# An attention and mixture-of-experts kernel: transposes, own-row loads, gate matmuls, shared-expert groups and weight conversions placed anew

**Trace summary.** One profiled execution on the slowest core, in us unless ns is written; L12 is line 12 of the kernel. 1 busy time (PEld: TensorE's weight loads), 2 busy tenths in 40 slices (PEclk: granted clock), 3 DMA queues, 4 the chain that ended last, 5 costly groups with the idle time before them and its releaser, 6 DMA issues.

```text
span 1739.3 us, 25615 instructions; the slowest of 8 cores (1680.9 to 1739.3 us)
## 1 busy us (share of the span) xinstructions
PE 1425.5 (82%) x8335; PEld 713.6 (41%) x8335; DVE 735.4 (42%) x1280; ACT 657.1 (38%) x1046; POOL 392.2 (23%) x419
## 2 busy tenths in 40 slices
PE   3676787999999999666776985899989898997674
PEld 2333343444544544333443442444545454543231
DVE  6443454454645534344445800222222222223666
ACT  6554554654554533433432221333333332331010
POOL 1000000000000011100000423453435444444651
PEclk9888898999999999888887997999999999998897
DMA  9641827397766679999732139776686757666997
GB/s 217 164 109 61 146 73 146 98 141 144 134 130 120 121 97 146 159 169 168 177 92 70 25 47 271 275 225 229 186 281 234 226 167 216 217 194 208 326 394 280
DMA packets 90240, 299.34 MB, mean 172 GB/s; under 512 B 25920, under 2 KB 30272, under 8 KB 79360
## 3 DMA queue, kind: packets, MB, share of 16 engines
q0 software_dynamic: 55408, 176.15, 47.8%
q1 hardware_dynamic: 34704, 121.56, 20.4%
HBM read 483.89 MB, written 116.92 MB: 345 GB/s over the span
## 4 chain that ended last, share of the span: by engine, by line
PE 54%; DMA 30%; DVE 8%; issue 5%; ACT 2%; POOL 1%; SPq 0%; DVEq 0%; another core or an unknown queue 0%; ACTq 0%; POOLq 0%
DMA STG<-x_own 11%; PE PS_PV L864 10%; PE PS_SO L1238 7%; PE PS_SE L1238 6%; PE PS_PV L1255 6%; DMA OVB<-wup_d,WIDX 6%; PE PS_SO L838 5%; PE PS_SE L838 4%; DMA out<-OVB 4%; DMA ACC<-qk_img 3%; PE PS_T L787 2%; PE PS_SE L814 2%; DMA KV<-wdn_d,WIDX 2%; DMA STG<-x_seq 2%; PE PS_T L1212 1%
## 5 line engine op out<-in xcount | busy, mean ns | idle before, releaser
L864 PE MATMUL PS_PV<-KV,PTS 128*128 128x512 bf16 x608 | 155.3, 413 | 9.4 <-DVE ACC L628 9.4
L748 ACT COPY PTS<-PS_T 128x1024 bf16<-128x1024 bf16 (+1 forms) x88 | 85.2, 968 | 152.5 <-PE PS_T L851 152.5
L1307 ACT COPY PBF<-PS_T 128x1024 bf16<-128x1024 bf16 x79 | 80.0, 1012 | 135.2 <-PE PS_T L1212 135.2
L516 POOL DMA_DIRECT2D wup_d<-w_img x32 | 16.8, 525 | 482.2 <-PE PS_SO L838 358.0
L623 DVE SCALAR_TENSOR_TENSOR ACC<-ACC,SM,PS_PV 128x1024 f32<-128x1024 f32 x56 | 71.7, 1280 | 100.5 <-PE PS_PV L864 100.2
L864 PE MATMUL PS_PV<-VP,PTS 128*128 128x512 bf16 x480 | 110.5, 383 | 3.0 <-DVE ACC L623 2.0
L1340 DVE TENSOR_TENSOR STG<-STG,PS_SE 128x512 bf16<-128x512 f32 x40 | 27.5, 688 | 193.2 <-PE PS_SE L1238 193.2
L1352 DVE COPY Q<-PS_PV 128x512 f32<-128x512 f32 x79 | 54.7, 692 | 128.0 <-PE PS_PV L1255 120.4
L1255 PE MATMUL PS_PV<-KV,STG 128*128 128x512 bf16 x424 | 101.0, 381 | 6.9 <-DMA KV<-wdn_d,WIDX 5.4
L838 PE MATMUL PS_SO<-KV,Q 128*128 128x512 bf16 x432 | 102.5, 391 | 0.0
L864 PEld LDWEIGHTS PS_PV<-KV,PTS 128*128 128x128 bf16 x608 | 62.9, 106 | 86.5 <-issue 32.9
(11 more groups left out here) (219 smaller groups left out, 2852.9 us busy)
## 6 DMA issues: line engine op xcount, KB each, us to landing
y_d<-Q SPq DMA_DIRECT2D x79, 512.0 KB
wup_d<-w_img POOLq DMA_DIRECT2D x32, 1024.0 KB, 13.9
STG<-x_seq SPq DMA_DIRECT2D x46, 512.0 KB, 7.6
wdn_d<-w_img POOLq DMA_DIRECT2D x16, 1024.0 KB, 12.9
STG<-x_own SPq DMA_DIRECT2D x29, 512.0 KB, 5.8
ACC<-x_seq SPq DMA_DIRECT2D x18, 512.0 KB, 13.2
x_d<-ACC SPq DMA_DIRECT2D x16, 512.0 KB, 10.9
OVB<-x_d SPq DMA_DIRECT2D x16, 512.0 KB, 6.9
```

Source lines behind the costliest of these rows:

```text
L748: s.copy(pts(kind, i)[:, 0:w], PS_PT[:, 0:w]).then_inc(s_pts, 1)
L864: op = t.matmul(PS_PV[:, half * 512:(half + 1) * 512], src[:, kt * 128:(kt + 1) * 128], vslice(p, kt, half * 512, 512), start=(kt == 0), s ...
L1307: s.copy(lane2(XT, q, D), PXT).then_inc(s_xte, 1)
```

**Starting point.**

| | us |
|---|---|
| time before, median of 3 | 1735.89 |
| lowest, highest | 1730.04, 1861.02 |
| the profiled execution: its time | 1740.83 |
| its span (core 5, the slowest) | 1739.3 |
| spans of the 8 cores | 1680.9 to 1739.3 |
| PE, DVE, ACT, POOL busy | 1425.5 (82%), 735.4 (42%), 657.1 (38%), 392.2 (23%) |
| DMA packets | 299.34 MB, mean 172 GB/s |

**Task.**

```python
def attn(x, qk, ov):
    scores = einsum('bsd,de,bte->bst', x, qk, x) / 32
    attn = softmax(where(causal, scores, -inf))
    return einsum('bst,btd,de->bse', attn, x, ov)

def ffn(x, gate_w, w1, w2, w3, ws1, ws2, ws3):
    weights, indices = gate(x, gate_w)      # softmax of 16 logits, top 2 groups, top 4 experts
    c = zeros(T, 16).at[tokens, indices].add(weights)
    a = silu(einsum('td,edi->tei', x, w1)) * einsum('td,edi->tei', x, w3)   # inter 512
    y = einsum('tei,eid,te->td', a, w2, c)
    z = silu(x @ ws1) * (x @ ws3) @ ws2      # inter 1024
    return y + z

x = x + attn(layernorm(x), qk, ov)
x = x + ffn(layernorm(x), gate_w, w1, w2, w3, ws1, ws2, ws3)
```

**Modification.**

- In a unit, the first waiting transpose of rows now comes ahead of the probabilities' transpose and is copied by ScalarE; the second stays behind the `pv` product and is copied by VectorE. Rows loaded in one unit are transposed in the next.
- Own rows are loaded into ACC itself, as soon as `fin` has read the slot, two steps ahead of the residual; the second normalisation writes a buffer of its own (XNRM) and no longer waits for the store of x2.
- The gate takes 16 matmuls in place of 24: the first eight have 32 columns (both parts of the gate's weights), and a sum over pairs on VectorE adds the halves.
- The closing steps have a lag less, six drain steps in place of seven, and each drain step holds one shared group.
- Of the 48 conversions, 38 are due by the start of panel 0 (32 before), 6 in its 16 steps (16 before), and 4 beside the later shared groups.
- Shared outputs have eight buffers' worth of places; the last four are added to x2 after the first gathers are issued, and the order of `sh`, `z` and `token` is another.

```diff
     def unit(kind, i, n_load, n_tr, extra=()):
         if kind:
             out.append((kind, i))
         out.extend(e for e in extra if e[0] == "xh")
+        if ntr[0] < n_tr:
+            tr(False)
         pv = pend_pv.pop(0) if pend_pv else None
...
-        tr_to(n_tr)
+        while ntr[0] < n_tr:
+            tr(True)
...
     def phase(units, nprod, skip=0):
         u = len(units)
-        last = u - 1 - skip
+        room = u - 1 - skip
+        each = [0] * skip + [nprod // room + (k < nprod % room) for k in range(room)] + [0]
+        n = done
         for k, (kind, i) in enumerate(units):
-            want = done + max(0, min(nprod, -(-nprod * (k + 1 - skip) // last)))
-            unit(kind, i, want, done + nprod if k == u - 1 else want - 2)
-        return done + nprod
+            unit(kind, i, n + each[k], n)
+            n += each[k]
+        return n
...
-    for s in range(NSLOT + 7):
+    for s in range(NSLOT + NDRAIN):        # NDRAIN = 6
         extra = []
-        for kind, lag in (("norm2", 5), ("split", 6), ("xh", 7), ("xl", 7), ("fin", 2),
-                          ("ft", 3), ("ov", 4), ("ln2", 4), ("gate", 7)):
+        for kind, lag in (("norm2", 5), ("xh", 6), ("xl", 6), ("fin", 2), ("ft", 3), ("ov", 4),
+                          ("gate", 6), ("ln2", 4), ("split", 5)):
             if 0 <= s - lag < NSLOT:
                 extra.append((kind, s - lag))
-        unit("qk" if s < NSLOT else None, P0 + s, NSRC, NSRC, extra)
+        if s < NSLOT:
+            unit("qk", P0 + s, NSRC, NSRC, extra)
+        else:
+            unit("sh", s - NSLOT, NSRC, NSRC, extra)
     out.append(("escore", 0))
 
-    early = [("sh", i) for i in range(6)] + [("rank", 0)]
-    early += [("sh", 6), ("sh", 7), ("sh", 8), ("z", 0), ("sh", 9), ("z", 1), ("sh", 10),
-              ("z", 2), ("sh", 11), ("token", 0), ("z", 3)]
-    early += [("sh", i) for i in range(12, NEARLY)]
-    early += [("z", m) for m in range(4, 8)]
+    early = [("sh", i) for i in range(NDRAIN, 13)]
+    early += [("rank", 0), ("sh", 13), ("z", 0), ("sh", 14), ("z", 1), ("sh", 15), ("z", 2),
+              ("z", 3), ("z", 4), ("token", 0), ("z", 5), ("z", 6), ("z", 7)]
...
-            s.wait_ge(s_norm, NSRC)
-            s.dma_start(XOWN, x_own[0]).then_inc(s_xown, 16)
-            for m in range(NSLOT + 2):
-                if m < NSLOT:
+            for k in range(NSLOT + 3):
+                if k < NSLOT:
+                    s.wait_ge(s_fin, k + 1)
+                    s.dma_start(acc(k), x_own[k]).then_inc(s_xown[k % 4], 16)
...
+                m = k - 2
+                if 0 <= m < NSLOT:
                     s.wait_ge(s_res, m + 1)
-                    s.dma_start(x2_d[m], acc(m)).then_inc(s_x2[m % 2], 16)
-                    if m + 1 < NSLOT:
-                        s.dma_start(XOWN, x_own[m + 1]).then_inc(s_xown, 16)
...
+                    s.dma_start(x2_d[m], acc(m)).then_inc(s_x2[m % 4], 16)
...
-                    due = min(48, (i + max(0, i - P0)) * 48 // 84)
+                    due = i * 38 // P0 if i <= P0 else 38 + (i - P0) * 6 // 16
...
+                    if i >= 8 and nconv < 3 * NEXP:
+                        convert(nconv)
+                        nconv += 1
+                elif kind == "z" and i < 4:
+                    add_shared(g, i)
...
-                    v.tensor_add(acc(i), XOWN, score("ov", i)[:, :]).then_inc(s_res, 1)
+                    v.tensor_add(acc(i), acc(i), score("ov", i)[:, :]).then_inc(s_res, 1)
...
                 elif kind == "norm2":
-                    s.wait_ge(s_x2[i % 2], 16 * (i // 2 + 1))
-                    norm(NSRC + i, acc(i), acc(i))
+                    if i >= 1:
+                        s.wait_ge(s_split, 2 * i)
+                    norm(NSRC + i, XNRM, acc(i))
...
-                    for part in range(3):
-                        for dch in range(8):
-                            cols = slice(dch * 128, (dch + 1) * 128)
-                            lhs = lane2(XLOT, i, D)[:, cols] if part == 1 else accb(i)[:, cols]
-                            goff = 128 if part == 2 else 0
-                            op = t.matmul(PS_TF[:, 512:528], lhs, ...)
+                    for dch in range(8):
+                        t.matmul(PS_TF[:, 512:544], accb(i)[:, dch * 128:(dch + 1) * 128],
+                                 view(GW[:, dch * 16:(dch + 1) * 16], (128, 2), (1, 16)), ...)
+                    for dch in range(8):
+                        op = t.matmul(PS_TF[:, 512:528],
+                                      lane2(XLOT, i, D)[:, dch * 128:(dch + 1) * 128],
+                                      GW[:, dch * 16:(dch + 1) * 16], ...)
...
             rows(2)
             up(2)
             down(1)
+            for i in range(4, 8):
+                add_shared(g, i)
             for q in range(NTILE):
...
-            for i in range(4):
-                s.wait_ge(s_x2z[i], 16 * 2)
             rows_copy(0)
```

More of the change, by code:

```diff
@@ L31 @@
 NEARLY = 16
+NDRAIN = 6
 NSH = 32
@@ L81, in schedule @@
 def schedule():
-    out = []
+    out, by_vector = [], set()
     pend_pt, pend_pv = [], []
@@ L90, in load_to, with tr @@
             nload[0] += 1
[L92 to L95, removed]
+    def tr(vector):
+        out.append(("tr", ntr[0]))
+        if vector:
+            by_vector.add(out[-1])
+        ntr[0] += 1
     def unit(kind, i, n_load, n_tr, extra=()):
@@ L108, in unit @@
         load_to(n_load)
-        for e in extra:
-            if e[0] in ("norm2", "split"):
-                out.append(e)
+        out.extend(e for e in extra if e[0] == "norm2")
         if pv is not None:
@@ L116, in unit @@
             pend_pt.append(i)
-        tr_to(n_tr)
-        for e in extra:
-            if e[0] not in ("norm2", "split", "xh"):
-                out.append(e)
+        while ntr[0] < n_tr:
+            tr(True)
+        out.extend(e for e in extra if e[0] not in ("norm2", "xh"))
     for n in range(12):
         load_to(n + 1)
-        tr_to(n - 1)
+        while ntr[0] < n - 1:
+            tr(True)
     done = 12
@@ L161, in schedule @@
             out.append(("shx", e[1]))
-    return out
-STEPS = schedule()
+    return out, by_vector
+STEPS, TR_BY_VECTOR = schedule()
 def counts(*kinds):
@@ L181 @@
 N_PVZ = counts("pv", "z")
-BY_VECTOR = {u for u in N_TRB if u[0] in ("xl", "gate")
-             or (u[0] == "tr" and (u[1] < 20 or u[1] % 2 == 0))}
+BY_VECTOR = TR_BY_VECTOR | {u for u in N_TRB if u[0] in ("xl", "gate")}
 TRB_USE = {n: u for u, n in N_TRB.items()}
@@ L256, in build_program @@
         s_acc = sem("attention_acc_updated")
-        s_xown = sem("own_rows_loaded")
+        s_xown = [sem(f"own_rows{i}_loaded") for i in range(4)]
         s_rl = sem("row_sum_inverted")
@@ L272, in build_program @@
         s_xrow = [sem(f"xrow{i}_stored") for i in range(2)]
-        s_x2 = [sem(f"x2_{i}_stored") for i in range(2)]
+        s_x2 = [sem(f"x2_{i}_stored") for i in range(4)]
         s_cnt = sem("expert_counts_done")
@@ L362, in build_program @@
         GWF = ACC[:, 7 * D:7 * D + 128]
-        XOWN = STG[:, 0:D]
+        XNRM = STG[:, 0:D]
         XHI = STG[:, D:2 * D].bitcast(BF16)
@@ L387, in build_program @@
         PRANK, PTOK = PS_TF[:, 0:512], PS_TF[:, 512:1024]
-        ZB = [STG[:, 0:D], STG[:, D:2 * D], STG[:, 2 * D:3 * D], PBF[:, :].bitcast(F32)]
+        ZB = [STG[:, 0:D], STG[:, D:2 * D], STG[:, 2 * D:3 * D], XLOT[:, :].bitcast(F32),
+              STG[:, 2 * D:3 * D], XLOT[:, :].bitcast(F32), SILG, H3G]
         def stg(n):
@@ L446, in wait_copied, with wait_x2_stored @@
                 t.wait_ge(s_ca, TRB_COPIES[use])
+        def wait_x2_stored(eng, m):
+            eng.wait_ge(s_x2[m % 4], 16 * (m // 4 + 1))
         def wait_trb_free(t, kind, i):
@@ L481, in early_sync @@
                 s.dma_start(stg(n), src).then_inc(s_stg[stage_of(n)], 16)
-            s.wait_ge(s_norm, NSRC)
-            s.dma_start(XOWN, x_own[0]).then_inc(s_xown, 16)
-            for m in range(NSLOT + 2):
-                if m < NSLOT:
-                    s.wait_ge(s_res, m + 1)
-                    s.dma_start(x2_d[m], acc(m)).then_inc(s_x2[m % 2], 16)
-                    if m + 1 < NSLOT:
-                        s.dma_start(XOWN, x_own[m + 1]).then_inc(s_xown, 16)
[L490 to L497, removed]
+            for k in range(NSLOT + 3):
+                if k < NSLOT:
+                    s.wait_ge(s_fin, k + 1)
+                    s.dma_start(acc(k), x_own[k]).then_inc(s_xown[k % 4], 16)
+                if k == NSLOT - 1:
+                    s.wait_ge(s_qk, NSTEP)
+                    s.dma_start(TAB, tabd).then_inc(s_tab, 16)
+                m = k - 2
+                if 0 <= m < NSLOT:
+                    s.wait_ge(s_res, m + 1)
+                    s.dma_start(x2_d[m], acc(m)).then_inc(s_x2[m % 4], 16)
+                m = k - 3
+                if 0 <= m < NSLOT:
+                    s.wait_ge(s_split, 2 * m + 1)
```

(64 more changed lines are left out.)

**Estimate beforehand.** The prediction took DMA, mostly the software queue's weight conversions, to bound the closing steps. From 1736 us it took 55 (closing steps), 5 (drain) and 37 (tail), giving 1639; allowing for hidden waits it said 1644 us, between 1615 and 1678.

**Effect.** Faster: a run takes 6.9% less time than it did.

| | us |
|---|---|
| before, median | 1732.97 |
| after, median of 4 | 1615.9 |
| ratio, 95% interval | 0.9315 [0.9231, 0.9399] |
| profiled execution of after: its time, its span (core 5) | 1624.02, 1622.3 |
| spans of its 8 cores | 1570.0 to 1622.3 |

The change made the kernel about 119 us faster (6.85% of 1733, by the ratio). The forecast was a gain of 92 us, to 1644 us, in a range that began at 1615 us. Each median includes one execution that took over 100 us longer than the others (in that of after, the cores of one die had a granted clock of 0.84), and the ratio leaves these two out.

A forecast was written before the change was run, and what follows sets the result against it.

The forecast's parts named there:

- the early panels: Panels before the closing steps: transposes set apart may save 5 us of TensorE's waits, conversions move there; zero counted for both.
- the tail: Behind the drain, first shared group to first tile: 137 us become about 100, gathers following token matmuls; 37 us less.
- What bound the closing steps: Sixteen closing steps: paced by DMA, not TensorE; 16 of 18.5 us a step in the own-row load.
- two halves: Closing steps: conversions fall from sixteen to six, traffic from about 230 to about 155 us; own rows asked two steps ahead.
- the closing term: Twelve closing steps: each falls from 18.5 us to 13.5 to 14 us, 4.6 us a step, 55 us.
- 5 for the drain: Drain: loses one of seven steps but takes in six shared groups; about 5 us less.
- The moved conversions found room: Early panels: six conversions moved there, 46 us of engine time, fit where the DMA share is 0.62; zero counted.
- the first tile: Expert tile at 1082.5 us, ending the 137 us from the first shared group; 37 us less predicted there.

**Why the prediction was right in its cause and short in its size.**

The kernel became 119 us faster, from 1733 to 1616 us by the medians (ratio 0.9315); 92 us had been forecast. The main cause is the conversion pace: with eleven of the sixteen weight conversions taken out of the closing steps and nothing else changed, the kernel took 1662.1 us (ratio 0.9609), 69 us of the gain. The new spread of loads and transposes over the early panels, with the two transposes of a unit set apart, gave 34 us alone (1696.9 us, ratio 0.9809). Both together gave 1637.2 us (0.9482); the remaining 1.7%, some 29 us, lie for the most part in what follows the last gate. The step of the prediction that failed is the one that counted the early panels as nothing (the keys are worked off from panel 7 to panel 0, and panel 0 holds the closing steps): they gave 44.6 us. The eleven full closing steps were also priced too low, and the gain in the tail, from the last gate to the third expert tile, too high.

- **What bound the closing steps: right, and tested both ways.** The prediction said that they go at the pace of the DMA, mostly of the software queue's conversions, and not of TensorE. The kernel before with the new pace alone took 193.4 us from the first to the last residual, against 262.9; the kernel after with the old pace went back to 241.1 us, at a DMA share of 1.01. That only the software queue converts is also what the Trainium skill states ("DMA: Bandwidth & Descriptors", SWDGE vs HWDGE vs iDMA); the trace agrees, all 48 conversions are issued by GpSimd and run on the software queue, q0.
- **The own-row loads: credited for a part that they did not earn.** The prediction named two halves, less traffic and loads asked for two steps ahead. With the traffic reduced, the old loads sufficed: 190.8 us in the closing steps without the new loads, the smaller gate and the shorter lag, 192.4 us with them. At the old pace the closing steps took 241.1 us with all other changes in place, against 262.9 us before; the early load may have a part in that, but it was not run alone, and the store of x2 then becomes the wait, 23 to 30 us at a time.
- **The size of the closing term: 55 us were counted, and 5 for the drain; 70.5 us came from the first to the last residual.** The eleven steps before the drain gave 66.3 us of it and the last four residuals, which fall in the drain, 4.1 us; the drain's 5 us were about right. The old step was read off two neighbouring loads, 18.5 us apart; over eleven steps it was 19.1 us. The new one was taken as 13.5 to 14 us by scaling the busy time of a stretch whose granted clock was 0.84. That work needed 14.15 us of TensorE a step over the eleven steps before, at a clock of 0.85, and 12.61 us with the new pace alone, at 0.99. In after, whose gate has 8 matmuls fewer, the step took 13.05 us. So 6.0 us a step and not 4.6. The clock went from 0.85 to 1.00 in those steps as TensorE's idle time went. That activity releases a throttle which is the default state is the rule of the Trainium skill ("TensorE: Matmul & The Clock Gate", Part 1), and the trace agrees: behind a wait of 7.36 us a product of 16 matmuls takes 5.28 us at a granted clock of 0.68, where the same product in a row of work takes 3.62 us.
- **The early panels: counted as zero, the step that failed.** The prediction granted the transposes 5 us and then struck them out against the conversions moved there. Panel 0 began 44.6 us earlier on core 5, 22.7 of it in panel 6 alone; with spread and transposes alone it was 39.3 us, with the new pace alone 13.4, with these together 41.7. The rows for it were on the page of before: TensorE busy at 6 to 8 tenths, mostly at a clock of 8 tenths, in slices 1 to 6 (counted from 0). In panels 6 to 4 TensorE waited 57.2 us, 35.2 of it ahead of a transpose of rows whose predecessor in the same buffer had not been copied; the copy stood in its engine's list behind the statistics or the normalisation of newer rows, which in the longest case had not yet arrived. With the loads spread evenly and the transposes of a unit set apart, this wait falls to 13.3 us (1696.9 us); with the spread alone it stays at 32.6 us, but panel 0 still begins at 589.1 us, and the kernel takes 1709.6 us. What setting the two transposes apart adds to the time is not settled, as the intervals overlap.
- **The moved conversions found room: right in sum, at a price.** The DMA share rose to 0.95 and above from 305 us on, the median load of rows took 17.6 us in panel 3 and 21.8 us in panel 2, and TensorE still worked 88 of 91 us in panel 2. With the transposes apart, panels 3 to 1 took 271.8 and 272.2 us at the old pace and 277.4 to 281.1 us at the new one, but panels 6 to 4 took 220 us in place of 230. Why those became shorter with more conversions beside them was not tried.
- **The tail: 37 us counted, 29.7 us to the third tile, 18.8 us to the seventh.** What the prediction called the first tile is the third. It counted 56 us of routing, 5 of token matmuls and some 35 of gathers with nothing between. Routing and token matmuls took 61.8 us from the last gate, as counted; then the gathers waited 7.4 us for the last conversion, where before they had waited 42.8 us behind the shared outputs; and from the first gather to the third tile 38.0 us passed, against 33.3 before. All eight additions to x2 now land beside the gathers, four pushed back by the late conversions and four issued behind the first gathers; before, most had landed ahead of them. The third tile's up weights took 30.0 us in place of 25.4, and the fourth tile began 21 us after the third, where it had been 6. With the late conversions put into the closing steps the tail was 11.4 us shorter and the closing steps 16.6 us longer, and the time was the same, 1616.8 us; the fourth tile still came 19.6 us after the third, so that gap is not the conversions'. How the tail's gain divides between the six shared groups in the drain and the order behind it was not tried.

**What to carry to other kernels.**

Where a stage's DMA share is 1.0, as in these closing steps, the transfer that the chain names was only the one that waited last (a load before, a store once the load came early): count the engine time of all queues per stage, and move what has no deadline into a stage with room, but no more than it holds. Read every stage in which TensorE is below 9 tenths, also one that the change seems only to touch: a copy that stands in an engine's list behind work on newer data holds up everything that shares its buffer. And price compute that will run without gaps from a stretch at full clock, not from one that had been waiting.

**What the runs showed of the hardware.**

- A converting transfer on the software queue costs much more engine time for its bytes than a plain one. The software queue, which carried the conversions and the converting loads of the shared weights, took 7.6 us of all 16 engines for a MB written in the closing steps before (79.5% of 100 us for 10.43 MB) and 7.3 us after (47.4% of 130 us for 8.40 MB); the hardware queue's plain loads and stores took 3.1 and 2.8 us.
- With the DMA at 0.99 to 1.01 the time from issue to landing of a store or load of 512 KB in the closing steps was 11.7 us (median of the stores before) to 30 us; at 0.76 the medians were 4.4 to 7.1 us.
- An addition of 512 KB to x2 in DRAM took 5.2 to 6.2 us in the kernel before, with little beside it; in after it took 26 to 37 us behind queued conversions and 29 to 36 us beside the gathers.
